# Grouped attention in a decoder kernel: the mask leaves the second score pass, and GpSimd writes zero over the weights above the diagonal

## The chip, the cores and the metric

One core of one Trainium2 chip. The metric is the device time of one execution in microseconds; lower is better. Engines: PE is TensorE, DVE is VectorE, ACT is ScalarE, POOL is GpSimd, SP is the engine that issues most of the transfers.

## The reference, cut to what matters

The program is a two-layer decoder on x of 4 x 512 x 128 (f32): a long convolution, a cross attention, a grouped causal attention with a mixture of experts, a hyperbolic attention, a memory attention and a second mixture. The change touches the grouped causal attention alone: 16 heads of width 8 in 4 groups; the 4 heads of a group share keys and values.

```python
scores = einsum('bghsd,bgtd->bghst', Q, K) / sqrt(D_K)          # S = 512
mask = triu(full((S, S), -1e9), k=1)
attn = softmax(scores + mask, axis=-1)
out = einsum('bghst,bgtd->bghsd', attn, V)
```

## The kernel before, in words

`grouped_attention` (from line 1494) works in STEPS = 16 steps, one for each batch b and group g. A step holds 16 units n: c = n // 4 is a chunk of 128 positions, i = n % 4 a head of the group. Each step has two passes over the scores, and they are woven together:

- **First pass, two steps ahead** (`max_scores`, lines 1736 to 1751): for 128 queries of chunk c, TensorE writes the scores against keys 0 to 128c+127 into `psA` (a ring of 3): one matmul over the keys left of the diagonal block (line 1748), one that adds the mask by an identity product (1750), one for the diagonal block (1751). VectorE takes the row maximum (1864) and frees the ring's place (`a_max`). Five small VectorE operations (1873 to 1877) and three transfers put the maxima as extra rows into `q`.
- **Second pass, this step** (`attend`, lines 1761 to 1775): for 128 keys of chunk c, TensorE writes the transposed scores, less the maxima, for queries 128c to 511 into `psB` (a ring of 3). Three matmuls: the queries right of the diagonal block (1772, absent for c = 3), the mask on the diagonal block (1774), the diagonal block (1775). ScalarE takes the exponential into `att` (1843) and frees the place (`b_exp`).
- **Values** (`values`, lines 1777 to 1789): four heads' weighted sums into `psO`, for chunk c, f32, the heads in separate column groups of the array.
- **Output**: ScalarE copies `psO` (1832), TensorE turns it (`turn_out`, 1800), VectorE divides by the row sum (1884, 1885).

TensorE's order is written out by hand (lines 1803 to 1816), and it waits in that order:

```python
for n in range(CH * HPG // 2):
    for m in (2 * n, 2 * n + 1):
        if exists(it + 2):
            max_scores(*ahead(b, g, 2), m)
        attend(b, g, m)
    if n == 1 and exists(it + 1):
        turn_maxima(*ahead(b, g, 1))
    if n == 4 and not first(it, 1):
        turn_out(*ahead(b, g, -1))
    if n % 2 == 1 and n >= 3:
        values(b, g, (n - 3) // 2)
values(b, g, CH - 1)
```

So `values` for chunk 0 stands behind unit 7, for chunk 1 behind unit 11, for chunk 2 behind unit 15 and for chunk 3 right after it. `attend` of unit m waits for the exponential of unit m - 3, `max_scores` of unit m for the maximum of unit m - 3. ScalarE copies the last step's `psO` behind its exponential of unit 3 (line 1846). The last two steps have no first pass, since there is no step two ahead. `att` and `va` are double buffers over steps. GpSimd, before, only copies the values of one group into `va` once a step (lines 1724, 1729).

Of the kernel before, what the change touches and what calls it, by code (L numbers as in the profile page):

```python
# [20 lines left out]
ALU = mybir.AluOpType  # L21
# [3 lines left out]
P = 128  # L25
BATCH, SEQ, D = 4, 512, 128
TOKENS = BATCH * SEQ
TILES = TOKENS // P
CH = SEQ // P
# [1464 lines left out]
def grouped_attention(nc, A, x, xn, xnT, ident, preload=None):  # L1494
# [12 lines left out]
    with Stage(nc, "ga") as st:  # L1507
# [130 lines left out]
        with Stage(nc, "ga2") as s2:  # L1638
# [18 lines left out]
            m_rows = [s2.sem(f"m_rows{n}") for n in range(2)]  # L1657
            b_scores = s2.sem("b_scores")
            b_exp = s2.sem("b_exp")
            o_mm = s2.sem("o_mm")  # L1660
            o_copied = s2.sem("o_copied")
            o_turned = s2.sem("o_turned")
# [26 lines left out]
            with s2.block() as block:  # L1689
# [24 lines left out]
                @block.gpsimd  # L1714
                def _(pool):
                    pool.memset(va[:, :, :, :], 0.0).then_inc(va_clean, 1)
                    pool.wait_ge(va_clean, 1)
                    pool.memset(va[:, :, :, DH:DH + 1], 1.0).then_inc(va_clean, 1)
                    pool.wait_ge(va_clean, 2)

                    def step(b, g):

                        pool.wait_ge(o_mm, GROUPS * b + g - 1)
                        pool.tensor_copy(va[:, g % 2, :, 0:DH], v[:, bass.ds(CH * b, CH), DH * g:DH * g + DH]).then_inc(va_ready, 1)

                    for g in range(GROUPS):
                        if g >= 2:
                            pool.wait_ge(o_mm, g - 1)
                        pool.tensor_copy(va[:, g % 2, :, 0:DH], v[:, 0:CH, DH * g:DH * g + DH]).then_inc(va_ready, 1)
                    for b in range(1, BATCH):  # L1730
                        for g in range(GROUPS):
                            step(b, g)

                @block.tensor
                def _(pe):
# [25 lines left out]
                    def attend(b, g, n):  # L1761

                        it = GROUPS * b + g
                        if n == 0:
                            pe.wait_ge(m_rows[g % 2], 96 * b + 48 * (g // 2) + 48)
                        c, i = n // HPG, n % HPG
                        m = 16 * it + n
                        if m >= 3:
                            pe.wait_ge(b_exp, m - 2)
                        keys, queries = k[0:SPLIT + MROWS, g, P * c:P * c + P], q[0:SPLIT + MROWS, g, i, :]  # L1770
                        if c < CH - 1:
                            pe.matmul(psB[:, m % 3, P * c + P:SEQ], keys, queries[:, P * c + P:SEQ], start=True, stop=True)  # L1772
                        out = psB[:, m % 3, P * c:P * c + P]
                        pe.matmul(out, ident_bf[:, :], mask_bf[:, 1, :], start=True, stop=False)
                        pe.matmul(out, keys, queries[:, P * c:P * c + P], start=False, stop=True).then_inc(b_scores, 1)  # L1775

                    def values(b, g, c):

                        it = GROUPS * b + g
                        if c == 0:  # L1780
                            pe.wait_ge(va_ready, it + 1)
                            if not first(it, 1):
                                pe.wait_ge(o_copied, it)
                        pe.wait_ge(b_exp, 16 * it + 4 * c + 4)
                        for i in range(HPG):
                            mm = pe.matmul(psO[VW * i:VW * i + VW, P * c:SEQ], va[:, g % 2, c, :], att[:, g % 2, c, i, P * c:SEQ],
                                           start=(c == 0), stop=(c == CH - 1), skip_group_check=True)
                        if c == CH - 1:
                            mm.then_inc(o_mm, 1)
# [1111 lines left out]
```

## Time and profile before

| | |
|---|---|
| median of 3 runs | 1352.97 us (1352.41 to 1353.62) |
| profiled execution: its own time | 1364.93 us |
| profiled execution: span | 1362.9 us |
| PE / DVE / ACT / POOL busy in the span | 71% / 69% / 56% / 39% |
| the sixteen steps of grouped attention | 277 to 461 us of the span, with their first maxima |
| one steady step (GpSimd's copy from 318.93 to 329.33) | 10.40 us |

Times in the rows are microseconds from the start of the span. A row of the timeline merges neighbouring instructions of one line; "x4" is their count, and the square bracket tells how long the engine was idle ahead of it and who released it. Matmuls are pipelined: a row's duration has the fill of the array in it, so what a matmul costs in a stream is read from the start of one to the start of the next.

### The profile page before, as it was taken

To read this page: it belongs to the slowest core of one execution; us is meant where nothing else is said; L and a number is where in the kernel's file an instruction comes from. 1 tells how busy PE (TensorE), PEld (TensorE's weight loads), DVE (VectorE), ACT (ScalarE), POOL (GpSimd) and SP (SyncE) were. 2 spreads that over 40 slices of the span, in tenths; PEclk is the share of its full clock that TensorE was granted. 3 is DMA by queue.
4 is the path that set the end of the run, shared out by engine and by line. 5 is a ranking of instruction groups with operands and counts; after the bars stand their busy time and mean duration, and the time that the engine had idled before them with its cause. 6 is when DMAs were issued, how large, how long until landed. Compare 5 with 4: busy or idle time off the path is not lost. (4 is left out here: it accounts for less than half of the span.)

```text
span 1362.9 us, 17675 instructions
## 1 busy us (share of the span) xinstructions
PE 965.6 (71%) x5593; PEld 493.3 (36%) x5593; DVE 939.1 (69%) x2073; ACT 764.7 (56%) x986; POOL 525.6 (39%) x418
## 2 busy tenths in 40 slices
PE   5886822579999736999275687778889776355275
PEld 2453221246666426999120011111111111034265
DVE  6676688468888263444579989999999996245401
ACT  4204513226666612444153699999999999921022
POOL 0000000200000004664156788888788878100264
PEclk9987965659999957999685556665555665666588
DMA  4001000112110005665244001000100000021145
GB/s 145 0 0 28 0 0 19 61 42 85 51 42 26 9 32 172 205 208 166 78 119 132 23 25 45 23 24 23 41 29 23 24 24 0 0 64 36 56 136 138
DMA packets 60155, 80.26 MB, mean 59 GB/s; under 512 B 14049, under 2 KB 37405, under 8 KB 59809
## 3 DMA queue, kind: packets, MB, share of 16 engines
q1 hardware_dynamic: 51072, 67.33, 16.2%
q0 software_dynamic: 3968, 8.13, 2.1%
q10 hardware_dynamic: 5024, 3.67, 0.8%
q8 instruction: 47, 0.77, 0.2%
q14 instruction: 44, 0.35, 0.1%
HBM read 63.56 MB, written 15.34 MB: 58 GB/s over the span
## 5 line engine op out<-in xcount | busy, mean ns | idle before, releaser
L2496 POOL TENSOR_TENSOR hb_t<-hb_t,hb_r 128x512 f32<-128x512 f32 x248 | 363.2, 1501 | 68.3 <-ACT hb_r L2312 66.8
L2509 DVE TENSOR_SCALAR hb_dpos<-hb_psR 128x1024 f32<-128x1024 f32 x128 | 155.8, 1218 | 19.8 <-PE hb_psR L2239 14.1
L2261 PE MATMUL hb_psO<-hb_t,ha_va 128*9 128x512 f32 x512 | 112.0, 974 | 67.6 <-ACT hb_t L2335 67.6
L2517 DVE SCALAR_TENSOR_TENSOR hb_t<-hb_psR,hb_dpos 128x1024 f32<-128x1024 f32 x128 | 155.2, 1212 | 0.4 <-PE hb_psR L2248 0.4
L2248 PE MATMUL hb_psR<-ha_q,ha_k 20*128 20x512 bf16 x256 | 120.9, 569 | 48.6 <-DVE hb_dpos L2509 48.5
L1843 ACT ACTIVATE ga_att<-ga_psB 128x512 f32<-128x512 f32 (+3 forms) x256 | 102.1, 453 | 74.7 <-PE ga_psB L1775 70.0
L1864 DVE TENSOR_REDUCE ga_nm<-ga_psA 128x1 f32<-128x128 f32 (+3 forms) x256 | 114.3, 485 | 35.8 <-PE ga_psA L1751 32.3
L2239 PE MATMUL hb_psR<-ha_q,ha_k 78*128 78x512 bf16 x256 | 122.0, 577 | 9.5 <-DMA ha_k<-hsx 3.6
L2335 ACT ACTIVATE hb_t<-hb_t 128x4096 f32<-128x4096 f32 x32 | 113.8, 3602 | 0.0
L2526 DVE SCALAR_TENSOR_TENSOR hb_r<-hb_t 128x1024 f32<-128x1024 f32 x64 | 104.7, 1636 | 0.0
L1625 POOL MEMSET ga_q<- 64x8192 bf16 x1 | 6.9, 6919 | 251.4 <-POOLq L1552 251.4
L1378 DVE SCALAR_TENSOR_TENSOR m2x_e_hT<-m2x_e_psG,m2x_e_bias,m2x_e_act_out 128x128 f32<-128x128 f32 x156 | 43.9, 344 | 66.0 <-PE m2x_e_psG L1304 46.2
L1263 POOL DMA_INDIRECT m2x_e_xt<-m2x_tokens,m2x_source x39 | 37.7, 967 | 102.7 <-POOLq L1046 73.6
L1347 ACT ACTIVATE m2x_e_act_out<-m2x_e_psU,m2x_e_bias 128x128 f32<-128x128 f32 x156 | 44.6, 369 | 54.8 <-PE m2x_e_psU L1298 38.4
L1263 POOL DMA_INDIRECT m1x_e_xt<-m1x_tokens,m1x_source x23 | 22.2, 965 | 128.9 <-POOLq L1046 117.8
L1750 PE MATMUL ga_psA<-ga_mask_bf,ga_ident_bf 128*128 128x128 bf16 x256 | 59.5, 234 | 16.1 <-PEq L250 15.2
L2248 PEld LDWEIGHTS hb_psR<-ha_q,ha_k 20*128 20x128 bf16 x256 | 15.7, 102 | 150.0 <-DVE hb_dpos L2509 127.7
L206 PE MATMUL ln_tp<-all_ident,all_xn 128*128 128x128 f32 x80 | 23.9, 455 | 61.0 <-DVE all_xn L165 60.1
L2312 ACT ACTIVATE hb_r<-hb_r 128x4096 f32<-128x4096 f32 x16 | 57.9, 3617 | 15.9 <-DVE hb_r L2526 15.8
L2239 PEld LDWEIGHTS hb_psR<-ha_q,ha_k 78*128 78x128 bf16 x256 | 19.1, 112 | 128.3 <-issue 65.1
L2318 ACT ACTIVATE hb_r<-hb_t 128x4096 f32<-128x4096 f32 x16 | 57.6, 3602 | 4.1 <-DVE hb_t L2517 4.1
L1772 PE MATMUL ga_psB<-ga_q,ga_k 75*128 75x384 bf16 (+2 forms) x192 | 53.7, 282 | 8.6 <-ACT ga_att L1843 4.8
(469 smaller groups left out, 2211.8 us busy)
## 6 DMA issues: line engine op xcount, KB each, us to landing
m2x_e_w<-in_L_ffn_W_dram SPq DMA_DIRECT2D x78, 256.0 KB
m1x_e_w<-in_L_ffn_W_dram SPq DMA_DIRECT2D x23, 256.0 KB
ga_q<-qx SPq DMA_DIRECT2D x48, 96.0 KB
ha_q<-hqx SPq DMA_DIRECT2D x48, 96.0 KB
ha_k<-hkx SPq DMA_DIRECT2D x48, 96.0 KB
hy_fwd<-in_const_fwd_dram SPq DMA_DIRECT2D x1, 2048.0 KB
f_down<-in_L_ffn_W_dram ACTq DMA_DIRECT2D x4, 512.0 KB, 4.5
hsx<-hp_aparts SPq DMA_DIRECT2D x6, 288.0 KB, 4.1
```

Of the source, the lines that this page charges most:

```text
L1263: pool.indirect_dma_start(out=xt[:, t % XR, :], out_offset=None, in_=ex.tokens, in_offset=bass.IndirectOffsetOnAxis(ap=source[:, t:t + 1], ...
L1750: pe.matmul(out, ident_bf[:, :], mask_bf[:, 0, :], start=True, stop=False)
L1843: act.activation(att[:, g % 2, c, i, P * c:SEQ], psB[:, m % 3, P * c:SEQ], ACT.Exp, scale=SCALE).then_inc(b_exp, 1)
L1864: dve.tensor_reduce(nm[:, g % 2, i, c:c + 1], psA[:, (16 * it + n) % 3, 0:P * c + P], AX.X, ALU.max, negate=True).then_inc(a_max, 1)
L2239: mm = pe.matmul(psR[:, dist_slot(n), i, :], k[0:ROWS, it % 2, i0 + i, P * c:P * c + P], q[0:ROWS, it % 2, i0 + i, :], start=True, stop=True)
L2248: mm = pe.matmul(psR[:, side_slot(n), i, :], k[SIDE:SIDE + SROWS, it % 2, i0 + i, P * c:P * c + P], q[SIDE:SIDE + SROWS, it % 2, i0 + i, : ...
L2261: mm = pe.matmul(psO[32 * i:32 * i + VW, :], va[:, CH * (it // G) + c, HPG * (it % G) + i, :], t[:, (2 * it + form) % T_QUADS, 2 * half + ...
L2335: act.activation(tt, tt, ACT.Exp, scale=(-1.0, -2.0)[form]).then_inc(w_ready, 1)
L2496: half_sum = pool.tensor_tensor(tt, tt, rr, ALU.add)
L2509: dve.tensor_scalar(dpos[:, n % 2, :], psR[:, dist_slot(n), :, :].rearrange("p i t -> p (i t)"), 0.0, None, ALU.max).then_inc(dpos_ready, 1)
L2517: dve.scalar_tensor_tensor(out=unit(t, n), in0=psR[:, side_slot(n), :, :].rearrange("p i t -> p (i t)"), scalar=CAP, in1=dpos[:, n % 2, :] ...
L2526: dve.scalar_tensor_tensor(out=unit(r, n), in0=tt, scalar=1.0, in1=tt, op0=ALU.add, op1=ALU.mult).then_inc(m_ready, 1)
```

## The change

`attend` no longer adds the mask for chunks 0, 1 and 2: the three matmuls (1772, 1774, 1775) become a single one over queries 128c to 511. Chunk 3 keeps its mask product. The exponential is taken of unmasked scores there, and GpSimd then writes zero into the diagonal block's weights where the query comes before the key: one `affine_select` for each chunk, over four heads x 128 columns of `att` (f32, 128 partitions x 512 elements, in place). It waits for the chunk's four exponentials and counts `cut`. `values` of chunks 0 to 2 waits for `cut` in place of `b_exp`. GpSimd's copy into `va` for the next step now stands behind the step's second `affine_select`, and all are written out without a loop in the program.

```diff
--- before.py
+++ after.py
@@ -1657,6 +1657,7 @@
             m_rows = [s2.sem(f"m_rows{n}") for n in range(2)]
             b_scores = s2.sem("b_scores")
             b_exp = s2.sem("b_exp")
+            cut = s2.sem("cut")
             o_mm = s2.sem("o_mm")
             o_copied = s2.sem("o_copied")
             o_turned = s2.sem("o_turned")
@@ -1718,18 +1719,26 @@
                     pool.memset(va[:, :, :, DH:DH + 1], 1.0).then_inc(va_clean, 1)
                     pool.wait_ge(va_clean, 2)
 
-                    def step(b, g):
-
-                        pool.wait_ge(o_mm, GROUPS * b + g - 1)
-                        pool.tensor_copy(va[:, g % 2, :, 0:DH], v[:, bass.ds(CH * b, CH), DH * g:DH * g + DH]).then_inc(va_ready, 1)
-
-                    for g in range(GROUPS):
-                        if g >= 2:
-                            pool.wait_ge(o_mm, g - 1)
-                        pool.tensor_copy(va[:, g % 2, :, 0:DH], v[:, 0:CH, DH * g:DH * g + DH]).then_inc(va_ready, 1)
-                    for b in range(1, BATCH):
-                        for g in range(GROUPS):
-                            step(b, g)
+                    def spread(it):
+
+                        b, g = it // GROUPS, it % GROUPS
+                        if it >= 2:
+                            pool.wait_ge(o_mm, it - 1)
+                        pool.tensor_copy(va[:, g % 2, :, 0:DH], v[:, CH * b:CH * b + CH, DH * g:DH * g + DH]).then_inc(va_ready, 1)
+
+                    def cut_future(it, c):
+
+                        pool.wait_ge(b_exp, 16 * it + 4 * c + 4)
+                        weights = att[:, it % 2, c, :, P * c:P * c + P]
+                        pool.affine_select(out=weights, in_=weights, pattern=[[0, HPG], [1, P]], compare_op=ALU.is_ge, fill=0.0,
+                                           base=0, channel_multiplier=-1).then_inc(cut, 1)
+
+                    spread(0)
+                    for it in range(STEPS):
+                        for c in range(CH - 1):
+                            cut_future(it, c)
+                            if c == 1 and it + 1 < STEPS:
+                                spread(it + 1)
 
                 @block.tensor
                 def _(pe):
@@ -1768,11 +1777,12 @@
                         if m >= 3:
                             pe.wait_ge(b_exp, m - 2)
                         keys, queries = k[0:SPLIT + MROWS, g, P * c:P * c + P], q[0:SPLIT + MROWS, g, i, :]
+                        out = psB[:, m % 3, P * c:SEQ]
                         if c < CH - 1:
-                            pe.matmul(psB[:, m % 3, P * c + P:SEQ], keys, queries[:, P * c + P:SEQ], start=True, stop=True)
-                        out = psB[:, m % 3, P * c:P * c + P]
-                        pe.matmul(out, ident_bf[:, :], mask_bf[:, 1, :], start=True, stop=False)
-                        pe.matmul(out, keys, queries[:, P * c:P * c + P], start=False, stop=True).then_inc(b_scores, 1)
+                            pe.matmul(out, keys, queries[:, P * c:SEQ], start=True, stop=True).then_inc(b_scores, 1)
+                        else:
+                            pe.matmul(out, ident_bf[:, :], mask_bf[:, 1, :], start=True, stop=False)
+                            pe.matmul(out, keys, queries[:, P * c:SEQ], start=False, stop=True).then_inc(b_scores, 1)
 
                     def values(b, g, c):
 
@@ -1781,7 +1791,10 @@
                             pe.wait_ge(va_ready, it + 1)
                             if not first(it, 1):
                                 pe.wait_ge(o_copied, it)
-                        pe.wait_ge(b_exp, 16 * it + 4 * c + 4)
+                        if c < CH - 1:
+                            pe.wait_ge(cut, (CH - 1) * it + c + 1)
+                        else:
+                            pe.wait_ge(b_exp, 16 * it + 4 * c + 4)
                         for i in range(HPG):
                             mm = pe.matmul(psO[VW * i:VW * i + VW, P * c:SEQ], va[:, g % 2, c, :], att[:, g % 2, c, i, P * c:SEQ],
                                            start=(c == 0), stop=(c == CH - 1), skip_group_check=True)
```

TensorE, a steady step, from `attend` of unit 7 to `values` of chunk 0. Rows give line, operation, tiles, partitions x columns written, and the semaphores waited for; freed semaphores are used again under their old names (ln1_copied stands for `a_max`, hy_tap_ready for `o_copied`). Before:

```order
L1751 MATMUL ga_psA<-ga_k,ga_q 128x128
L1772 MATMUL ga_psB<-ga_q,ga_k 128x256 [waits ga2_b_exp]
L1774 MATMUL ga_psB<-ga_mask_bf,ga_ident_bf 128x128
L1775 MATMUL ga_psB<-ga_q,ga_k 128x128
L1786 MATMUL ga_psO<-ga_att,ga_va 32x512 [waits ga2_b_exp,hy_tap_ready]
```

With the change:

```order
L1757 MATMUL ga_psA<-ga_k,ga_q 128x128 [waits ln1_copied]
L1759 MATMUL ga_psA<-ga_mask_bf,ga_ident_bf 128x128
L1760 MATMUL ga_psA<-ga_k,ga_q 128x128
L1782 MATMUL ga_psB<-ga_q,ga_k 128x384 [waits ga2_b_exp]
L1799 MATMUL ga_psO<-ga_att,ga_va 32x512 [waits ga2_cut,hy_tap_ready]
L1757 MATMUL ga_psA<-ga_k,ga_q 128x256 [waits ln1_copied]
```

Three matmuls are one, and the first `values` matmul waits for GpSimd instead of ScalarE. Nothing else moved on TensorE, and the first pass reads as before.

GpSimd, from the start of the block into the second step. Before:

```order
L1718 MEMSET ga_va 128x8 [waits xa_ln1_sd_ready]
L1729 COPY ga_va<-ga_v 128x4x8 [waits xa_ln1_sd_ready]
L1729 COPY ga_va<-ga_v 128x4x8
L1729 COPY ga_va<-ga_v 128x4x8 [waits ga2_o_mm] x2
L1724 COPY ga_va<-ga_v 128x4x8 [waits ga2_o_mm] x12
```

With the change:

```order
L1719 MEMSET ga_va 128x8 [waits xa_ln1_sd_ready]
L1727 COPY ga_va<-ga_v 128x4x8 [waits xa_ln1_sd_ready]
L1733 ISA
L1733 AFFINE_SELECT ga_att<-ga_att 128x4x128 [waits ga2_b_exp] x2
L1727 COPY ga_va<-ga_v 128x4x8
L1733 AFFINE_SELECT ga_att<-ga_att 128x4x128 [waits ga2_b_exp] x3
L1727 COPY ga_va<-ga_v 128x4x8 [waits ga2_o_mm]
```

GpSimd gains three selections a step, 48 in all, and one instruction (ISA) that stands once ahead of the first of them; the same kind stands before and after ahead of the first GpSimd tensor operation of the hyperbolic attention (line 2450 before).

## Rows read from the trace of the kernel before

**Rows 1.** Windows: busy us of PE, PEld, DVE, ACT, POOL; granted clock; DMA share, GB/s.

```profile
277.00:303.00 26.00, 21.04 (x142) 14.20 (x142) 18.51 (x50) 5.61 (x9) 0.75 (x4) 0.50 0.12 44
308.50:318.90 10.40, 10.10 (x128) 6.92 (x127) 8.77 (x24) 6.73 (x17) 0.21 (x1) 1.00 0.28 89
```

**Rows 2.** Waits in 300 to 450 us: engine line <- releaser, total us, times, longest.

```profile
ACT ga_att L1843 <- PE ga_psB L1775: 49.2, 73, 1.9
...
PE ga_psB L1772 <- ACT ga_att L1843: 4.4, 14, 0.5
```

**Rows 3.** Timeline of TensorE: first half of one steady step (start us, us, instruction).

```profile
370.76 0.23 PE L1750 MATMUL ga_psA<-ga_mask_bf,ga_ident_bf 128*128 128x128 bf16 x1
...
370.89 0.33 PE L1772 MATMUL ga_psB<-ga_q,ga_k 75*128 75x384 bf16 x1
371.05 0.22 PE L1774 MATMUL ga_psB<-ga_mask_bf,ga_ident_bf 128*128 128x128 bf16 x1
...
373.84 0.22 PE L1751 MATMUL ga_psA<-ga_k,ga_q 72*128 72x128 bf16 x1
374.36 0.28 PE L1772 MATMUL ga_psB<-ga_q,ga_k 75*128 75x256 bf16 x1 [0.30 <-ACT ga_att L1843]
...
374.69 1.06 PE L1786 MATMUL ga_psO<-ga_att,ga_va 128*32 128x512 f32 x8
```

**Rows 4.** Timeline of ScalarE in the same step.

```profile
371.37 2.06 ACT L1843 ACTIVATE ga_att<-ga_psB 128x512 f32<-128x512 f32 x4 [1.02 <-PE ga_psB L1775]
373.30 0.63 ACT L1832 ACTIVATE ga_oT<-ga_psO 128x512 f32<-128x512 f32 x1
373.77 1.69 ACT L1843 ACTIVATE ga_att<-ga_psB 128x384 f32<-128x384 f32 x4
```

**Rows 5.** Timeline of VectorE in the same step.

```profile
372.85 0.83 DVE L1864 TENSOR_REDUCE ga_nm<-ga_psA 128x1 f32<-128x256 f32 x2 [0.28 <-PE ga_psA L1751]
...
376.12 1.02 DVE L1864 TENSOR_REDUCE ga_nm<-ga_psA 128x1 f32<-128x384 f32 x2 [0.47 <-PE ga_psA L1751]
...
379.12 3.06 DVE L1864 TENSOR_REDUCE ga_nm<-ga_psA 128x1 f32<-128x512 f32 x6 [0.46 <-PE ga_psA L1751]
```

**Rows 6.** Timeline of TensorE: second half of the step.

```profile
377.85 0.85 PE L1786 MATMUL ga_psO<-ga_att,ga_va 128*32 128x384 f32 x8
...
380.37 0.86 PE L1786 MATMUL ga_psO<-ga_att,ga_va 128*32 128x256 f32 x16
381.16 0.23 PE L1750 MATMUL ga_psA<-ga_mask_bf,ga_ident_bf 128*128 128x128 bf16 x1
```

**Rows 7.** GpSimd groups by form: busy us, mean ns, idle before.

```profile
L2496 POOL TENSOR_TENSOR hb_t<-hb_t,hb_r 128x512 f32<-128x512 f32 x248 | 363.2, 1501 | 68.3 <-ACT hb_r L2312 66.8 <-ACT hb_t L2319 1.5
...
L2476 POOL TENSOR_SCALAR hp_apart<-hp_norm 128x512 bf16<-128x512 f32 x1 | 1.9, 1940 | 0.1
...
L2473 POOL TENSOR_SCALAR hp_gap<-hp_gap 128x512 f32<-128x512 f32 x1 | 1.5, 1503 | 0.1
...
L2463 POOL MEMSET hp_headsum<- 128x256 f32 x1 | 0.3, 301 | 0.0
```

**Rows 8.** Timeline of ScalarE, then GpSimd, at the first tensor operation of line 2450.

```profile
683.30 0.63 ACT L2372 ACTIVATE hp_parts<-hp_rest 128x512 bf16<-128x512 f32 x1
...
684.02 2.27 POOL L2450 TENSOR_TENSOR hp_parts<-hp_rest,hp_parts 128x512 bf16<-128x512 f32 x2 [11.01 <-ACT hp_parts L2372]
```

**Rows 9.** Tail step: ScalarE, then TensorE.

```profile
448.75 1.45 ACT L1843 ACTIVATE ga_att<-ga_psB 128x256 f32<-128x256 f32 x4 [0.61 <-PE ga_psB L1775]
...
451.27 0.86 PE L1786 MATMUL ga_psO<-ga_att,ga_va 128*32 128x256 f32 x16
```

**Rows 10.** Step one at half clock: ScalarE, then TensorE.

```profile
298.39 0.60 ACT L1843 ACTIVATE ga_att<-ga_psB 128x512 f32<-128x512 f32 x1
...
301.48 1.08 PE L1786 MATMUL ga_psO<-ga_att,ga_va 128*32 128x512 f32 x4
```

**Rows 11.** Line 2450: the instruction ahead of its first tensor operation.

```profile
L2450 POOLq MODIFY_POOL_CONFIG  x2: 1/1/1, 672.9 to 672.9; - x2
```

## The prediction

> **What bounds the kernel now.** I first looked for the share of the span that the change can reach. The windows [rows 1] place the sixteen steps between 277 and 461 us, one seventh of the run. The first step and the maxima before it run at a granted clock of 0.50 (the 1.2 GHz level), the rest at 1.00 (2.4 GHz). Each full step takes 10.40 us, with PE 10.10 busy, DVE 8.77, ACT 6.73 and POOL 0.21. The waits of the steady stretch [rows 2] say that ACT waits for PE (73 times, 49.2 us), while PE waits for ACT only 14 times, 4.4 us in all, once a step. So PE's stream sets a step's length, but for one place, and the timeline shows which.
>
> The step from 370.76 to 381.16 [rows 3, 6]: PE issues its products back to back, 0.13 us for two of 128 columns (370.76 to 370.89) and 0.16 for 384 (370.89 to 371.05). At 373.84 it has done the first pass of unit 7 and then sits until 374.36, since `attend` of unit 7 needs the exponential of unit 4. That one is late because ScalarE is paced by itself here [rows 4]: four exponentials in 2.06 us from 371.37, the last ending at 373.43, then the copy of `psO` at 373.30, and unit 4 at 373.77. From 374.36 on PE is continuous: values of chunk 0 at 374.69, values of chunk 1 at 377.85, values of chunks 2 and 3 at 380.37, next step at 381.16. DVE idles 0.28, 0.47 and 0.46 us for PE [rows 5], so it has 1.21 us left a step.
>
> **The change, part by part.**
>
> *Mask products removed.* Twelve a step, 128 columns each, 0.06 us apart: 0.7 us of PE's stream. The three matmuls of a unit become one over the same columns otherwise, which adds nothing. Not all of it is on the path:
>
> 1. From the start of the step to `attend` of unit 7 the path goes through ScalarE. Only its start moves: the first exponential needs the scores of unit 0, which are done one mask product sooner. Gain 0.06. The other seven products of this half only lengthen the wait at 373.84.
> 2. Unit 7 itself: one matmul of 384 columns (0.16) in place of 0.24 between 374.36 and the end of its three; gain 0.08. `values` of chunk 0 could then start at 374.36 - 0.06 + 0.16 + 0.09 = 374.55, not 374.69.
> 3. Units 8 to 11: PE is the bound, and four products go: 0.23.
> 4. Units 12 to 15 (chunk 3) keep their mask: 0.
>
> That is 0.37 us a step if nothing new is waited for. DVE covers it: its idle shrinks from 1.21 to 0.84. Behind the step nothing stands in the way of a gain: the maxima's transfers are issued at about 375, five microseconds ahead of their use, and the next stage begins with products of this stage's output.
>
> *Selections added.* Their price T is the open number; no row shows this operation. From below: a memset of 256 columns takes 0.30 us, so 512 columns that are only written take 0.6 [rows 7]. From above: a one-input operation that compares and then multiplies 512 columns takes 1.94, one that does a single operation 1.50, [rows 7], and a two-input subtraction 1.14 (two in 2.27) [rows 8]. The selection reads one stream, makes the second (the position) itself and does one comparison; the two-input row, two streams and one operation, is nearest in kind, and I take T = 1.16, that row and a little for making the position, keeping 0.6 and 1.94 as the ends.
>
> The Trainium skill (GPSIMD Engine Reference, section 3.1) puts two inputs at about 2.6 cycles an element and a tight one-input loop at 1.8, 769 ns for 512 elements. By that price T would be 0.77 and nothing would wait at chunk 0 (a total of about -6.2). The same page calls GpSimd the wrong engine for ordinary elementwise work.
>
> *The new wait.* The wait for `cut` is on TensorE, in order, so all behind it waits too. A hand-over from ScalarE to GpSimd costs 0.09 us (an operation ending at 683.93, the next starting at 684.02 [rows 8]); back to PE I put 0.07, about the same.
>
> - Chunk 0: the last exponential ends at 373.43 - 0.06 = 373.37. The selection is through at 373.37 + 0.16 + T, and PE could start at 374.55. It waits s = T - 1.02, 0.14 us at T = 1.16. DVE and ScalarE drain meanwhile, and since PE is the bound afterwards the whole wait is paid.
> - Chunk 1: the exponential of unit 7 ended at 373.77 + 1.69 = 375.46 and ends 0.06 sooner; the values, now at 377.85, could start 0.37 sooner: 377.48 against 375.40, 2.0 us for T + 0.16, more with s. Hidden up to T = 1.9.
> - Chunk 2: the scores of unit 11 stand ahead of 377.85, their exponential takes about 0.4 and ends near 378.4; the values start at 380.37 [rows 6]: 1.9 us. Hidden. The copy into `va` (0.21 us) sits in that gap: hidden.
> - Last two steps: no first pass, so PE is thin and ScalarE paces. The exponentials of chunk 2 end at 450.20, its values start at 451.27 [rows 9], 1.07 later. With the gain the values could start 0.90 after the exponentials, less 0.16 for the hand-overs: a wait of T - 0.74, 0.42 at T = 1.16, on top of s.
> - First step: PE at half clock, each mask product 0.11, so eight of them ahead of `values` give 0.86 and four behind 0.23; part comes back because the work then pulled forward still runs at the low level. The last exponential of chunk 0 ends at 298.99 and the values start at 301.48 [rows 10]; they start 0.86 sooner and it ends 0.43 sooner, which leaves 2.06 for T + 0.16, so the selection is hidden, with 0.7 to spare. I put -1.0.
>
> **The sum** at T = 1.16: 13 steady steps x (-0.37 + 0.14) = -3.0; first step -1.0; last two 2 x (-0.37 + 0.14 + 0.42) = +0.4. Together -3.6 us: 1364.93 becomes 1361.3 for a profiled execution. That execution lies 12.0 us above the median of the runs; the difference carries over unchanged, so 1352.97 - 3.6 = **1349.4 us**. In general, for T above 1.02 the total is 17 T - 23.3: -6.0 at 1.02, zero at 1.37, +9.7 at 1.94. At T = 0.6 it is about -6.5 and can't be more.
>
> A measurement of this kernel can tell about 0.2%, 2.7 us, from no change. T below 1.21 is then faster, T above 1.53 slower.
>
> **Rivals.**
>
> - *The selection is slower than the slack (slower).* Place: `values` of chunk 0 in every steady step. It decides from T = 1.37. For it: both one-input rows of arithmetic, 1.50 and 1.94, lie above that point; and the selection of chunk 0 runs just when DVE splits the maxima, and two-input rows on GpSimd average 1.50 in the busy hyperbolic stage [rows 7] against 1.14. Against it: those one-input rows are other operations, and the two-input one is quicker in spite of two streams. At 1.94 it gives 1362.7, at 1.50 1355.2. Chance of T above 1.53: 0.26; of 1.21 to 1.53, which gives a time within 0.2% of before: 0.12.
> - *The second half doesn't shorten (same).* DVE's 1.21 us of idle time is in three places, and its reductions of 128x384 and the output have to fit into fewer PE microseconds. If DVE takes over as the bound for units 8 to 11, the 0.23 are lost: 13 x (-0.14 + 0.14) - 1.0 + 2 x 0.2 = about -0.6 or, with T lower, -2: 1351 to 1352.4. For it: DVE is 8.77 busy of 10.40. Against it: the idle stretch of 0.47 stands right there. Chance 0.12.
> - *Code for the selection is fetched when it first runs.* The change adds a configuration instruction like the one at 672.9 [rows 11]. There the first operation started 0.09 us after its input [rows 8], 11 us behind the instruction, so nothing of it showed. Here 20 us lie between, the block's start at 277 and the first exponentials at 296 to 299. If a fetch began only at the first selection, at most those 11 us were paid less the 0.7 to spare in step one, so up to +10.3 once, 1359.7; the middle of it gives about 1354. Chance 0.04. The Trainium skill (GPSIMD Engine Reference, section 2.1) states about 6 us at the first call to freshly loaded code. By that figure the total would be about +1.7; the row at 684.02 shows no such delay.
>
> **How the numbers follow.** The forecast, T below 1.21 with the second half shortening, has 0.46 and gives 1346.5 to 1350.3. Faster by over 0.2%: 0.46. Within 0.2%: 0.12 + 0.12 + 0.03 = 0.27. Slower: 0.26 + 0.01 = 0.27. The range of 8 in 10 goes from 1346.0 (half a microsecond below the lower end of T) to 1360.0 (T = 1.78); what lies above it is the slow end of the first rival and what a chunk 1 wait would add from T = 1.9.
>
> **What the changed profile would show.** PE would have 384 fewer matmuls in all, 192 of them on the mask; a steady step of 10.17 us; a selection row near 1.16 us; 0.1 to 0.2 us of PE waiting for GpSimd at `values` of chunk 0, once a step, and none at chunk 1; the stretch from there to the next step shorter by 0.23. A step of 10.5 us with such waits above 0.4 us shows the first rival, a step of about 10.4 with DVE never idle the second, a late first `values` the third. I am wrong if a steady step gains the full 0.7 us, or if the time moved outside 277 to 461 us.

## The result: 6 us less, and the profile after

The changed kernel takes 1347.43 us against 1353.72 of the kernel before in the same series of runs (medians of 12 and 12): a ratio of 0.9955, 95% interval 0.9943 to 0.9967. By the ratio that is 6.1 us less, 4.5 to 7.7 (the two medians are 6.3 apart).

The profiled executions are 19 us apart (spans of 1362.9 and 1343.7 us), and most of that has nothing to do with the change. The last mixture begins with this gather in the one and in the other:

```profile
1281.84 1.09 POOL L1263 DMA_INDIRECT m1x_e_xt<-m1x_tokens,m1x_source  x1 [117.79 <-POOLq L1046]
```

```profile
1273.61 1.09 POOL L1263 DMA_INDIRECT m1x_e_xt<-m1x_tokens,m1x_source  x1 [116.87 <-POOLq L1046]
```

From there to the end of the span it took 81.1 us in the profiled execution of before and 70.1 in the one of after. In e4's profiled execution (below), with the time of before, it is 70.1 too, so those 11 us are most of what put the execution of before 12 us above its median. Of the other 8 us, which stand ahead of that gather, 4.9 lie in the stage (worked out below) and 0.9 ahead of its first exponential. The remaining 2.4 lie between the stage's last copy and the gather, a stretch of 821.1 us before and 818.7 after; the same stretch takes 819.4 us in e1 and 823.7 in e3, so it differs by as much from execution to execution. The change has to be read inside its stage.

GpSimd's timeline of one step of the changed kernel (start us, us, instruction, idle before):

```profile
309.39 0.63 POOL L1733 TENSOR_SCALAR_AFFINE_SELECT ga_att<-ga_att 128x512 f32<-128x512 f32 x1 [4.80 <-ACT ga_att L1856]
311.41 0.63 POOL L1733 TENSOR_SCALAR_AFFINE_SELECT ga_att<-ga_att 128x512 f32<-128x512 f32 x1 [1.39 <-ACT ga_att L1856]
311.99 0.21 POOL L1727 COPY ga_va<-ga_v 128x32 f32<-128x32 f32 x1
313.97 0.63 POOL L1733 TENSOR_SCALAR_AFFINE_SELECT ga_att<-ga_att 128x512 f32<-128x512 f32 x1 [1.77 <-ACT ga_att L1856]
319.40 0.63 POOL L1733 TENSOR_SCALAR_AFFINE_SELECT ga_att<-ga_att 128x512 f32<-128x512 f32 x1 [4.80 <-ACT ga_att L1856]
```

A steady step, from one chunk 0 selection to the next, takes 10.01 us (10.02 in the mean over twelve), where it took 10.40. A selection takes 0.63 us. GpSimd's group of selections:

```profile
L1733 POOL TENSOR_SCALAR_AFFINE_SELECT ga_att<-ga_att 128x512 f32<-128x512 f32 x48 | 30.4, 634 | 144.0 <-ACT ga_att L1856 144.0
```

TensorE's timeline of one step, to be held against [rows 3, 6]:

```profile
366.81 0.23 PE L1759 MATMUL ga_psA<-ga_mask_bf,ga_ident_bf 128*128 128x128 bf16 x1
366.88 0.22 PE L1760 MATMUL ga_psA<-ga_k,ga_q 72*128 72x128 bf16 x1
366.94 0.38 PE L1782 MATMUL ga_psB<-ga_q,ga_k 75*128 75x512 bf16 x1
367.15 0.22 PE L1759 MATMUL ga_psA<-ga_mask_bf,ga_ident_bf 128*128 128x128 bf16 x1
...
369.27 0.22 PE L1760 MATMUL ga_psA<-ga_k,ga_q 72*128 72x128 bf16 x1
369.47 0.34 PE L1782 MATMUL ga_psB<-ga_q,ga_k 75*128 75x384 bf16 x1
...
369.76 0.22 PE L1760 MATMUL ga_psA<-ga_k,ga_q 72*128 72x128 bf16 x1
370.35 0.34 PE L1782 MATMUL ga_psB<-ga_q,ga_k 75*128 75x384 bf16 x1 [0.36 <-ACT ga_att L1856]
370.61 1.07 PE L1799 MATMUL ga_psO<-ga_att,ga_va 128*32 128x512 f32 x8
...
373.51 0.85 PE L1799 MATMUL ga_psO<-ga_att,ga_va 128*32 128x384 f32 x8
...
376.03 0.86 PE L1799 MATMUL ga_psO<-ga_att,ga_va 128*32 128x256 f32 x16
376.83 0.23 PE L1759 MATMUL ga_psA<-ga_mask_bf,ga_ident_bf 128*128 128x128 bf16 x1
```

Unit 0's scores are one matmul of 512 columns, issued at 366.94 with the next at 367.15 (0.21 us). The first pass of unit 7 is issued at 369.76 and `attend` of unit 7 at 370.35. TensorE still waits there, 0.59 us from start to start where it was 0.52 before, 0.36 against 0.30 of it idle. That is only 0.07 more, though the mask products of units 0 to 6 are gone by then. Most of the time that they took has become waits of the same kind one and two units earlier: ahead of unit 6's scores the two starts are 0.20 us apart (369.27 to 369.47), where they were 0.09 apart before. The values of chunk 0 start 3.80 us into the step (3.93 before), those of chunk 1 at 6.70 (7.09 before), the next step at 10.02. There is no wait for GpSimd in these rows.

ScalarE's timeline beside it, against [rows 4]:

```profile
367.35 2.06 ACT L1856 ACTIVATE ga_att<-ga_psB 128x512 f32<-128x512 f32 x4 [0.95 <-PE ga_psB L1782]
369.28 0.63 ACT L1845 ACTIVATE ga_oT<-ga_psO 128x512 f32<-128x512 f32 x1
369.75 1.69 ACT L1856 ACTIVATE ga_att<-ga_psB 128x384 f32<-128x384 f32 x4
```

The four exponentials and the copy take what they took; unit 4 starts 2.40 us after unit 0, as before. This is the chain that holds unit 7. VectorE, against [rows 5]:

```profile
368.72 0.77 DVE L1877 TENSOR_REDUCE ga_nm<-ga_psA 128x1 f32<-128x256 f32 x2 [0.28 <-PE ga_psA L1760]
...
369.70 0.49 DVE L1887 CAST ga_nmp<-ga_nmT 16x128 bf16<-16x128 f32 x1
...
372.05 1.02 DVE L1877 TENSOR_REDUCE ga_nm<-ga_psA 128x1 f32<-128x384 f32 x2 [0.32 <-PE ga_psA L1760]
...
374.78 3.67 DVE L1877 TENSOR_REDUCE ga_nm<-ga_psA 128x1 f32<-128x512 f32 x8 [0.30 <-PE ga_psA L1760]
```

Its idle time for TensorE is now 0.28, 0.32 and 0.30 us, 0.90 in all (1.21 before). Of its five small operations on the maxima one changed: a cast takes 0.49 us in place of 0.21.

### The profile page after: what moved, and what is told of

Read it like the earlier page. It is cut to its first block and busy times, and to the rows that moved or that the text cites. A ratio compares the mean times of both kernels' runs of the same rounds, so it can differ in the third digit from the quotient of the medians.

```text
span 1343.7 us, 16958 instructions
## 1 busy us (share of the span) xinstructions
PE 957.3 (71%) x5209; PEld 474.4 (35%) x5209; DVE 941.5 (70%) x2073; ACT 760.3 (57%) x986; POOL 555.2 (41%) x466
## 5 line engine op out<-in xcount | busy, mean ns | idle before, releaser
L2539 DVE SCALAR_TENSOR_TENSOR hb_r<-hb_t 128x1024 f32<-128x1024 f32 x64 | 101.4, 1584 | 0.0
L1733 POOL TENSOR_SCALAR_AFFINE_SELECT ga_att<-ga_att 128x512 f32<-128x512 f32 x48 | 30.4, 634 | 144.0 <-ACT ga_att L1856 144.0
L1347 ACT ACTIVATE m2x_e_act_out<-m2x_e_psU,m2x_e_bias 128x128 f32<-128x128 f32 x156 | 44.5, 368 | 70.2 <-PE m2x_e_psU L1298 70.1
L1782 PE MATMUL ga_psB<-ga_q,ga_k 75*128 75x512 bf16 (+2 forms) x192 | 63.2, 343 | 10.3 <-ACT ga_att L1856 6.9
```

The source lines that it names most:

```text
L1782: pe.matmul(out, keys, queries[:, P * c:SEQ], start=True, stop=True).then_inc(b_scores, 1)
L2539: dve.scalar_tensor_tensor(out=unit(r, n), in0=tt, scalar=1.0, in1=tt, op0=ALU.add, op1=ALU.mult).then_inc(m_ready, 1)
```

## The experiments

The measure that carries is the steady step, the interval between two of ScalarE's copies of `psO`, since it repeats to 0.02 us. Where the copy goes first (e7, e8, e10, e12) the last interval holds the whole last step and not only what follows its unit 3, so these four are compared with each other only. The last column is the ratio of times to the kernel before with its interval; the column ahead of it gives the last two of the fifteen intervals, which belong to the steps without a first pass.

| kernel | selections of 0.63 us ahead of a chunk's values | steady step | last two intervals | ratio |
|---|---|---|---|---|
| before | none | 10.40 | 8.50, 6.22 | 1 |
| changed | 1 | 10.02 | 8.12, 7.47 | 0.9955 (0.9943 to 0.9967) |
| e1 | 0 | 10.02 | 8.12, 7.47 | 0.9938 (0.9918 to 0.9958) |
| e2 | 2 | 10.26 | 8.75, 8.05 | 0.9978 (0.9960 to 0.9997) |
| e3 | 3 | 10.89, four of them 12.5 | 11.14, 9.06 | 1.0099 (1.0062 to 1.0135) |
| e4, all masks kept | 1 | 10.40 | 8.51, 6.22 | 0.9997 (0.9979 to 1.0016) |
| e5, chunk 2 only | 1, chunk 2 | 10.14 | 9.82, 7.54 | 0.9976 (0.9959 to 0.9993) |
| e6, chunks 0 and 1 only | 1 | 10.27 | 8.37, 7.75 | 0.9980 (0.9965 to 0.9994) |
| e7, copy first | 1 | 9.75 | 7.98, 9.54 | 0.9912 (0.9894 to 0.9930) |
| e8, copy first, all masks | none | 9.95 | 8.14, 8.15 | 0.9944 (0.9926 to 0.9962) |
| e9, masks in the last two steps | 1 | 10.02 | 8.51, 7.77 | 0.9956 (0.9941 to 0.9972) |
| e10, e7 with e9's masks | 1 | 9.75 | 8.31, 8.22 | 0.9923 (0.9907 to 0.9940) |
| e11, e10, copy first in steady steps only | 1 | 9.75 | 8.51, 7.77 | 0.9941 (0.9920 to 0.9961) |
| e12, copy first, no selection | 0 | 9.61 | 9.40, 7.83 | 0.9913 (0.9891 to 0.9935) |

### No selection (e1)

```diff
-                        for c in range(CH - 1):
-                            cut_future(it, c)
-                            if c == 1 and it + 1 < STEPS:
-                                spread(it + 1)
+                        if it + 1 < STEPS:
+                            spread(it + 1)
...
-                        if c < CH - 1:
-                            pe.wait_ge(cut, (CH - 1) * it + c + 1)
-                        else:
-                            pe.wait_ge(b_exp, 16 * it + 4 * c + 4)
+                        pe.wait_ge(b_exp, 16 * it + 4 * c + 4)
```

Expected:

> The changed kernel without the 48 selections; values wait for the exponentials again. The weights above the diagonal in the first three chunks are not zeroed, so this part of the computation is left out. Slack theory (a selection of 0.63 us fits wholly into the 1.02 us that chunk 0 leaves): a steady step stays at 10.02 us and the time at about -6.3 us against before. Rival (the selection costs something in spite of that, through the VectorE cast that went from 0.21 to 0.49 us beside it, or through the hand-overs): a steady step below 9.9 us and 2 us or more off the changed kernel's time.

Measured: 10.02 us a step, and every interval of the stage equal to the changed kernel's to 0.01 us. The selections are free on the path. They do cost VectorE something, which is gone without them; its cast in e1 (busy us, mean ns):

```profile
L1882 DVE CAST ga_nmp<-ga_nmT 16x128 bf16<-16x128 f32 x14 | 3.0, 214 | 0.5
```

So the 0.28 us that the cast took longer were paid out of VectorE's idle time. The rival falls. The times agree as far as they can: the ratios' intervals of e1 and of the changed kernel overlap.

### The selection two and three times (e2, e3)

```diff
                         pool.wait_ge(b_exp, 16 * it + 4 * c + 4)
+                        if it + c > 0:
+                            pool.wait_ge(more, k * ((CH - 1) * it + c))
+                        for n in range(k):      # k is 1 in e2, 2 in e3
+                            pool.affine_select(out=spare[:, n + 1, :, :], in_=spare[:, 0, :, :], pattern=[[0, HPG], [1, P]],
+                                               compare_op=ALU.is_ge, fill=0.0, base=0, channel_multiplier=-1).then_inc(more, 1)
                         weights = att[:, it % 2, c, :, P * c:P * c + P]
```

Expected:

> The changed kernel with one more selection of the same size, on a spare tile, ahead of each real one: T is 1.27 us in place of 0.63. Slack theory: TensorE waits T - 1.02 = 0.25 us at the values of chunk 0, a steady step takes 10.27 us, the time is 17 x 1.27 - 23.3 = -1.7 us against before. Rival (the selection is hidden whatever its length within this range, since ScalarE and VectorE have queued work to catch up): a step of 10.02 us and -6 us.

> As above with two more selections: T is 1.90 us, the upper end of the prediction's range. Slack theory: a wait of 0.88 us at chunk 0, none at chunks 1 and 2, a steady step of 10.90 us, +9.0 us against before. Rival: if the wait is partly taken up by work that is pushed together behind it, a step below 10.6 us and less than +4 us; if chunk 1 begins to wait too, above 11 us.

Measured in e2: a step of 10.26 us, which is 0.24 more than one selection gives; the slack theory said 0.25. The two selections of chunk 0, and TensorE's wait in the row of chunk 0's values:

```profile
340.52 0.64 POOL L1738 TENSOR_SCALAR_AFFINE_SELECT ga_spare<-ga_spare 128x512 f32<-128x512 f32 x1 [4.21 <-ACT ga_att L1864]
341.11 0.64 POOL L1741 TENSOR_SCALAR_AFFINE_SELECT ga_att<-ga_att 128x512 f32<-128x512 f32 x1
```

```profile
341.89 1.06 PE L1807 MATMUL ga_psO<-ga_att,ga_va 128*32 128x512 f32 x8 [0.17 <-POOL ga_att L1741]
...
352.15 1.06 PE L1807 MATMUL ga_psO<-ga_att,ga_va 128*32 128x512 f32 x8 [0.17 <-POOL ga_att L1741]
```

The second selection starts 0.59 us behind the first, so the pair takes 1.23 us and not 1.27. The time is 3.0 us under before (0.4 to 5.4), where the formula said 1.7. Measured in e3: most steps take 10.89 us (10.90 expected), and TensorE waits 0.81 us for GpSimd at chunk 0:

```profile
334.17 1.77 PE L1807 MATMUL ga_psO<-ga_att,ga_va 128*32 128x512 f32 x8 [0.81 <-POOL ga_att L1741]
...
346.67 0.64 PE L1807 MATMUL ga_psO<-ga_att,ga_va 128*32 128x512 f32 x4 [0.81 <-POOL ga_att L1741]
```

But four of the steps take 12.5. The first of these rows shows why: eight matmuls of these values take 1.77 us there, and 1.06 in steps without such a stretch. The windows around the first (PE, PEld, DVE, ACT, POOL busy, granted clock, DMA share, GB/s):

```profile
322.00:332.60 10.60, 9.66 (x101) 5.75 (x101) 9.25 (x23) 6.35 (x18) 5.42 (x10) 1.00 0.27 85
...
334.17:336.50 2.33, 2.33 (x13) 0.67 (x14) 0.91 (x3) 0.00 (x0) 2.05 (x4) 0.55 0.21 79
336.50:338.50 2.00, 2.00 (x17) 1.89 (x15) 1.48 (x4) 0.82 (x3) 0.00 (x0) 0.67 0.08 23
```

The granted clock fell to the 1.2 GHz level 0.2 us behind a wait of 0.81 us, after 10.6 us of a stream that was 9.66 busy. Such a stretch costs 1.6 us (12.49 against 10.89) and came four times in the steady part, each time 0.2 to 0.7 us behind the wait for GpSimd. But the same wait stands in each of the thirteen steps from the second to the last that has a first pass, and in nine of them the clock stayed at 1.00: the wait alone doesn't decide it. Two more such stretches came in the last two steps. The profiled execution of e3 was the slowest of its five, with a stage 17.8 us longer than that of before; 9.0 us by the formula and six stretches of 1.6 make 18.6. The five runs together lie 13.4 us above before (8.4 to 18.3), where the formula alone says 9.0; how many such stretches the other four had isn't recorded. In e2, with waits of 0.17 us, the clock stayed at 1.00 through the steady steps. The slack is thus confirmed from both sides, with a second price behind it that the formula didn't have.

### Selections and masks (e4)

The changed kernel with `attend` of the kernel before, all else as changed.

```diff
-                        out = psB[:, m % 3, P * c:SEQ]
                         if c < CH - 1:
-                            pe.matmul(out, keys, queries[:, P * c:SEQ], start=True, stop=True).then_inc(b_scores, 1)
-                        else:
-                            pe.matmul(out, ident_bf[:, :], mask_bf[:, 1, :], start=True, stop=False)
-                            pe.matmul(out, keys, queries[:, P * c:SEQ], start=False, stop=True).then_inc(b_scores, 1)
+                            pe.matmul(psB[:, m % 3, P * c + P:SEQ], keys, queries[:, P * c + P:SEQ], start=True, stop=True)
+                        out = psB[:, m % 3, P * c:P * c + P]
+                        pe.matmul(out, ident_bf[:, :], mask_bf[:, 1, :], start=True, stop=False)
+                        pe.matmul(out, keys, queries[:, P * c:P * c + P], start=False, stop=True).then_inc(b_scores, 1)
```

Expected:

> The selections and their waits as in the change, but TensorE keeps all mask products and the three matmuls of a unit, as before. Slack theory: the selection alone is free (chunk 0 then leaves 1.10 us), so a steady step is 10.40 us and the time within 1 us of before. Rival (part of the gain came from GpSimd's steps being written out without a loop, or the selection costs something by itself): a step that differs from 10.40 by 0.1 us or more.

Measured: 10.40 us a step, a ratio of 0.9997. The selection is free here too, and GpSimd's steps written out bring nothing. The whole gain is TensorE's.

### Which mask products were worth something (e5, e6)

`attend`, the wait of `values` and the selection are as changed for the chunks named and as before for the others.

```diff
+                        if c in (2,):           # e6: (0, 1)
+                            pe.matmul(psB[:, m % 3, P * c:SEQ], keys, queries[:, P * c:SEQ], start=True, stop=True).then_inc(b_scores, 1)
+                            return
...
-                            cut_future(it, c)
+                            if c in (2,):
+                                cut_future(it, c)
```

Expected:

> The change for chunk 2 alone: four of the twelve mask products go, one selection a step; chunks 0 and 1 keep their masks. Theory (the products are worth their 0.06 us only where TensorE is the bound, units 8 to 11): a steady step of 10.40 - 0.23 = 10.17 us. Rival (each of the twelve is worth the same share of the 0.38 us gained): 10.40 - 0.13 = 10.27 us.

> The change for chunks 0 and 1 alone: eight of the twelve mask products go, two selections a step. Theory (in the first half of a step ScalarE paces, and only the first unit's start and unit 7 count): 10.40 - 0.14 = 10.26 us. Rival (equal shares): 10.40 - 0.25 = 10.15 us.

Measured: two copies of `psO` in ScalarE's timeline of e5, and two in that of e6:

```profile
340.87 0.63 ACT L1848 ACTIVATE ga_oT<-ga_psO 128x512 f32<-128x512 f32 x1
...
351.01 0.63 ACT L1848 ACTIVATE ga_oT<-ga_psO 128x512 f32<-128x512 f32 x1
```

```profile
342.11 0.63 ACT L1848 ACTIVATE ga_oT<-ga_psO 128x512 f32<-128x512 f32 x1
...
352.38 0.63 ACT L1848 ACTIVATE ga_oT<-ga_psO 128x512 f32<-128x512 f32 x1
```

Steps of 10.14 and 10.27 us: four products gave 0.26, eight gave 0.13, together the 0.38 of the change (unrounded, 0.257 and 0.127). The theory expected 0.23 and 0.14. Equal shares (0.13 and 0.25) are out by a factor of two each way, so on average a product counts 0.065 us in chunk 2, where TensorE is the bound, and 0.016 in chunks 0 and 1. By the theory the 0.13 of these come from two products alone, those of unit 0 and unit 7; this experiment doesn't take them apart.

### The copy of psO first (e7, e8, e12)

The walk through the step left one wait of TensorE, at unit 7, and put it down to ScalarE's copy. e7 moves the copy in the changed kernel, e8 in the kernel before, and e12 is e7 without selections.

```diff
+                            if n == 0 and not first(it, 1):
+                                copy_out(it - 1)
                             act.wait_ge(b_scores, m + 1)
...
-                            if n == 3 and not first(it, 1):
-                                copy_out(it - 1)
```

Expected:

> The changed kernel with ScalarE's copy of the last step's output moved from behind unit 3's exponential to the start of the step, where ScalarE is idle 0.95 us. Theory (what is left of TensorE's wait at unit 7 comes from that copy): the exponential of unit 4 starts about 0.35 us sooner, and the values of chunk 0 then stand against the selection, at 0.3 us sooner: a steady step of 9.70 to 9.75 us and about -4 us against the changed kernel, -10 against before. Rival (the copy waits for the last values and only delays the first exponential by as much as it frees): 10.0 us.

> The kernel before with the same move of the copy. Theory: a steady step of 10.05 us, -5 us against before; TensorE, with its mask products, then waits nowhere, so the change on top of it (the run with both) would be worth more in the first half of the step than it was alone only until the selection is the limit. Rival: 10.4 us.

> The copy first, no mask products in chunks 0 to 2 and no selections (the weights above the diagonal in the first three chunks are not zeroed, so that part of the computation is left out). Theory (with the copy first, the selection of chunk 0 is the last to be ready and TensorE waits 0.16 us for it: it ends at 347.17 and the values start at 347.32, where they could start at 347.16): a steady step of 9.59 us in place of 9.75. Rival (it is still hidden): 9.75 us.

Measured in e7: 9.75 us a step. ScalarE's rows:

```profile
343.92 0.60 ACT L1845 ACTIVATE ga_oT<-ga_psO 128x512 f32<-128x512 f32 x1 [0.55 <-PE ga_psO L1799]
344.41 3.60 ACT L1858 ACTIVATE ga_att<-ga_psB 128x512 f32<-128x512 f32 x8
...
353.67 0.60 ACT L1845 ACTIVATE ga_oT<-ga_psO 128x512 f32<-128x512 f32 x1 [0.55 <-PE ga_psO L1799]
```

The copy now fills the idle time at the start of the step, and eight exponentials follow without a gap. The selection of chunk 0 and TensorE at unit 7 and the values behind it:

```profile
346.54 0.63 POOL L1733 TENSOR_SCALAR_AFFINE_SELECT ga_att<-ga_att 128x512 f32<-128x512 f32 x1 [4.88 <-ACT ga_att L1858]
```

```profile
346.91 0.34 PE L1782 MATMUL ga_psB<-ga_q,ga_k 75*128 75x384 bf16 x1
347.32 1.06 PE L1799 MATMUL ga_psO<-ga_att,ga_va 128*32 128x512 f32 x8
```

TensorE issues unit 7 at 346.91 and would have been ready for the values at about 347.16; the selection ends at 347.17 and they start at 347.32. In e12, without it, a step takes 9.61 us: the selection now costs 0.14 (expected 0.16). Over a whole run that is too little to see: e7 and e12 have ratios of 0.9912 and 0.9913. e8, the kernel before with the copy first, takes 9.95 (expected 10.05), 0.45 less than before; its time is 7.6 us less (5.1 to 10.0, expected 5). On top of this move the change brings 0.20 a step, not 0.38, and 0.34 without the selection (e12 against e8). So it isn't worth more in that company, as the expectation of e8 had it, but less. e7 is faster than both kernels: 1343.39 us, ratio 0.9912, which is 11.9 us under before (9.5 to 14.3, expected 10). The intervals of e7 and of the changed kernel don't meet.

### The clock in the last step (e9, e10, e11)

The changed kernel's last interval is 7.47 us where before has 6.22. Windows of the 8 us ahead of the last copy, before and changed (same columns as above, the clock is the third number from the end):

```profile
452.70:460.70 8.00, 6.97 (x76) 3.40 (x73) 0.55 (x2) 6.15 (x18) 0.00 (x0) 1.00 0.01 2
```

```profile
446.87:454.87 8.00, 6.95 (x52) 2.71 (x51) 0.55 (x2) 4.90 (x15) 1.90 (x3) 0.79 0.01 2
```

The granted clock, 1.00 before, averages 0.79: it stood at the low level for part of the last step. I put that down to the thinner stream of TensorE without the mask products and kept them in the last two steps.

```diff
-                        if c < CH - 1:
+                        if c < CH - 1 and it < STEPS - 2:
                             pe.matmul(psB[:, m % 3, P * c:SEQ], keys, queries[:, P * c:SEQ], start=True, stop=True).then_inc(b_scores, 1)
+                            return
...
```

(behind it the three matmuls of the kernel before). e10 is the same with the copy first. e11 is e10 with the copy behind unit 3 again in the last two steps.

Expected:

> The changed kernel, with the mask products and the three matmuls of a unit kept in the last two steps only; selections everywhere. Clock theory (TensorE's stream without the mask products is thin enough in the last steps for the granted clock to fall to the 1.2 GHz level, which gives back 1.6 us in the last step): the clock stays at 1.00 there, the last step takes 6.2 us in place of 7.47, the one before it 8.5 in place of 8.12; about 0.9 us off the changed kernel in all. Rival (the last step is longer because its values wait for the selections of chunks 1 and 2): still 7.4 us, since the selections are still there.

> ScalarE's copy first, and the mask products kept in the last two steps. A steady step stays at 9.75 us. Clock theory: the last step, 9.54 us with the copy first, falls to about 8.0 us (8.15 with all masks and the copy first, where the copy of the step before also comes sooner); about 1.2 us off the version with the copy first. Rival: it stays above 9 us.

> The same, but the copy goes first only in the steps that have a first pass; in the last two it stands behind unit 3 as before. Expected: steady step 9.75 us, the last intervals between copies near those of the kernel before, and the same or a slightly longer end than the version with the copy first throughout (in the last steps ScalarE paces, and a copy ahead of the first exponential delays it by less than it frees later). Rival (in a step where ScalarE paces throughout, it doesn't matter where the copy stands): within 0.3 us of it.

Measured, the same window in e9 and in e10:

```profile
447.69:455.69 8.00, 7.23 (x65) 3.38 (x65) 0.55 (x2) 4.66 (x15) 1.91 (x3) 0.79 0.01 2
```

```profile
443.65:451.65 8.00, 7.30 (x79) 3.64 (x76) 0.55 (x2) 6.08 (x17) 1.91 (x3) 1.00 0.01 2
```

In e9 the clock fell all the same (0.79), the last interval is 7.77 and the time is that of the changed kernel: the expectation failed. The rival of e9, that the selections lengthen the last step, fails as well, since e1, without any, has the same 8.12 and 7.47, and e4, with all, has 8.51 and 6.22. In e10 the clock stayed at 1.00 up to the last copy and the last interval is 8.22, as expected, but the time is no better than e7's (0.9923 against 0.9912). The low stretch had only moved: it comes 2 us behind e10's last copy, in the stage's output.

```profile
453.50:457.50 4.00, 3.60 (x17) 3.40 (x18) 0.08 (x1) 1.19 (x2) 0.00 (x0) 0.57 0.00 0
```

In e11 the last two intervals are e9's, 8.51 and 7.77; the second isn't near the 6.22 of before, as expected of it. The interval ahead of them is 12.03, since from there on the copy stands behind four exponentials again. The time is 0.9941.

So a low stretch came at or near the end of the stage in every version in which chunks lost their mask products, and in none of the three that keep them all (before, e4, e8). Keeping them in the last two steps alone doesn't prevent it. In these two steps e4 and e9 hold the very same instructions on every engine, and TensorE waits alike for unit 7 of the last step. Here is that wait's end in e9 and in e4:

```profile
448.98 0.37 PE L1784 MATMUL ga_psB<-ga_q,ga_k 75*128 75x256 bf16 x1 [0.47 <-ACT ga_att L1858]
```

```profile
456.86 0.28 PE L1781 MATMUL ga_psB<-ga_q,ga_k 75*128 75x256 bf16 x1 [0.47 <-ACT ga_att L1855]
```

In the 3.47 us from there the granted clock is 0.51 in e9 and 1.00 in e4, and the last intervals are 7.77 and 6.22: the low stretch costs 1.55 us, as in e3. What decides whether it comes lies further back, or in the moment at which the wait falls, and no run here tells which.

## Why the prediction was right, and what was off

The forecast was 3.6 us less (1349.4), with 1346.0 to 1360.0 as its range; measured were 6.1 us less, and a median of 1347.43. Direction and place were right, the size was low. The direction was less sure than it looks: the prediction gave 0.46 to a time more than 0.2% shorter, and a selection at the price of the slower one-input row (1.94) would by its formula have made the kernel slower, as e3 bears out. Point by point:

- *What bounds a step.* Right. TensorE's stream, but for the wait at unit 7, which belongs to ScalarE. The starts forecast for the values of chunk 0 and chunk 1 (3.79 and 6.72 us into the step, without a wait) came at 3.80 and 6.70, the step of 10.03 at 10.02. e5 and e6 show the split between the halves. One detail was off: the products that don't count were to lengthen the wait at unit 7 alone, and most of their time went into waits ahead of earlier units. The path is the same.
- *Price of the selection, T.* This is the term that was mis-sized: 1.16 forecast, 0.63 measured, at the lower end of the range kept for it (0.6). I took the two-input row (1.14) as the nearest in kind. The selection went at nearly the rate of a memset instead (0.30 for half the columns, [rows 7]), so reading one operand, making the position and comparing cost little on top of the 0.6 estimated from it. The Trainium skill's figure for a tight loop (GPSIMD Engine Reference, section 3.1; 769 ns for 512 elements) was closer than my row and still above what was measured. The total worked out beside it, about -6.2, doesn't follow from the prediction's own terms: at T = 0.77 they give -6.5.
- *Wait at chunk 0.* The rule "T - 1.02" held within 0.05 us: 0 at 0.63 (e1 equals the changed kernel), 0.24 with two selections (1.23 us from the start of the first to the end of the last) and 0.87 with three (1.85). The hand-over to TensorE, put at 0.07, is 0.14 in e2's rows and 0.15 in e7's. With T = 0.63 the prediction's own sum is 13 x -0.37 - 1.0 - 2 x 0.37 = -6.5; the runs gave -6.1.
- *Waits at chunks 1 and 2, library.* None, as forecast for this T. The first selection ran at 297.81 in 0.64 us, no longer than the others and 0.08 us behind its last exponential, so the code it needs was there; the third rival didn't come.
- *The parts.* From the first exponential to the last copy the stage took 164.55 us before and 159.66 after, 4.9 less. Twelve steady intervals gave 12 x 0.385 = 4.6, the start up to the first copy 0.8 (1.0 forecast for the first step), the two intervals behind the steady ones 0.8. The last gave 1.25 back, where the sum at T = 0.63 has a gain of 0.37 (at the forecast's 1.16 it had a loss of 0.2 for each of the last two steps). The prediction had no term for the clock there: a low stretch costs 1.6 us, by e3 and by e9 against e4, and -6.5 + 1.6 is the -4.9 of the stage.
- *The second rival* (VectorE takes over) didn't come either. It kept 0.90 us of idle time a step, where 0.84 was forecast.
- *What stays open.* The stage explains 4.9 of the 6.1 us; the rest is within the interval (4.5 to 7.7). That the measured total lies as near to -6.5 as it does is partly luck. Why the clock falls near the end of some versions is open.

## What to carry to other kernels

An operation taken out of a busy engine's stream is worth its issue time only where that engine ends the waits: walk through one period and mark who holds whom, half by half, before multiplying. For work that is given to an idle engine, the question is the gap between its input and the first reader, less the hand-overs; a step of a repeated loop gives that gap to a few hundredths of a microsecond, and doubling the work shows where it ends. When a price is unknown and the decision hangs on it, the nearest row by name can be off by two; keep the end of the range that the simplest row gives, and don't take it for unlikely.

## What the runs showed of the hardware

- A selection of 128 x 512 f32 with a two-level pattern on GpSimd takes 0.63 us, about half of a two-input subtraction of that size (1.14 to 1.16).
- It slows some of VectorE's operations that read and write SBUF, and not the copy from PSUM beside it. In e3, where GpSimd is busy through all three of these, both casts are longer (0.21 each in the kernel before), and so is the subtraction of two SBUF tiles (0.28 before):

```profile
L1896 DVE TENSOR_TENSOR ga_nmr<-ga_nmT,ga_nmp 16x128 f32<-16x128 f32 x12 | 7.4, 616 | 0.4
L1897 DVE CAST ga_nmp<-ga_nmr 16x128 bf16<-16x128 f32 x12 | 6.5, 538 | 0.4
L1895 DVE CAST ga_nmp<-ga_nmT 16x128 bf16<-16x128 f32 x12 | 5.9, 492 | 0.4
```

  The Trainium skill names such contention (GPSIMD Engine Reference, section 1: with VectorE's instructions in a two-port mode or with two SBUF inputs). The trace agrees for the subtraction, which has two SBUF inputs: 0.28 to 0.62 us. The cast has one; it went from 0.21 to 0.49 us, and no trace here shows in which mode it runs. The copy from PSUM stayed at 0.27.
- TensorE's granted clock fell from 1.00 to the 1.2 GHz level shortly behind single waits: in four of e3's thirteen steady steps 0.2 to 0.7 us behind one of 0.81 us, in a stream over 90% busy, and in e9's last step behind one of 0.47 us. Each cost about 1.6 us. The same waits without a fall stand in e3's other nine and in e4, so the wait's length doesn't tell. In e2's twelve steady intervals no wait of 0.17 us was followed by a fall.
